# Another order of the work on all engines in the first part of a two-layer attention and expert kernel

**Trace summary.** The page is one execution under the profiler, slowest core; times in us unless marked ns, Lnnn a source line. Parts: engine busy times, 40 slices in busy tenths (PEclk is TensorE's granted clock), DMA queues, the critical chain, the costliest instruction groups (busy, mean ns, idle before and its releaser), DMA issues. The chain is left out here.

```text
span 245.4 us, 4326 instructions; the slowest of 8 cores (239.4 to 245.4 us)
## 1 busy us (share of the span) xinstructions
PE 222.2 (91%) x1590; PEld 165.2 (67%) x1590; DVE 171.7 (70%) x439; ACT 110.7 (45%) x220; POOL 38.5 (16%) x43
## 2 busy tenths in 40 slices
PE   8689719999999999799989999999979999998894
PEld 8577618548865668466667786666758677867793
DVE  5599580169999688705798999823498889387671
ACT  2460756733669631565324423965423442343031
POOL 6660792620000000000000000000010000010000
PEclk9999965559999999979999999999999999999999
DMA  6998897048061070000100000000100000000000
GB/s 121 287 272 253 274 247 222 9 103 295 19 152 51 0 157 17 5 4 0 37 8 1 0 3 5 1 24 1 43 0 3 0 3 3 0 21 3 21 0 24
DMA packets 10141, 16.50 MB, mean 67 GB/s; under 512 B 2024, under 2 KB 7560, under 8 KB 9864
## 3 DMA queue, kind: packets, MB, share of 16 engines
q1 hardware_dynamic: 8856, 14.64, 21.4%
q10 hardware_dynamic: 1264, 1.57, 2.3%
HBM read 12.44 MB, written 2.88 MB: 62 GB/s over the span
## 5 line engine op out<-in xcount | busy, mean ns | idle before, releaser
L1252 PE MATMUL GU<-wgu_h,yT_split 128*128 128x512 f32 (+1 forms) x144 | 53.3, 416 | 0.0
L1272 PE MATMUL Y<-wd,work 128*128 128x256 f32 x136 | 36.7, 394 | 0.5 <-ACT work L689 0.5
L643 ACT ACTIVATE E<-S 128x1024 f32<-128x1024 f32 x30 | 29.9, 1023 | 7.3 <-PE S L1183 5.1
L850 DVE TENSOR_REDUCE mneg<-S 128x4 f32<-128x1024 f32 x26 | 31.2, 1218 | 2.8 <-PE S L1155 2.7
L1252 PEld LDWEIGHTS GU<-wgu_h,yT_split 128*128 128x128 f32 x144 | 27.1, 192 | 7.8 <-issue 1.0
L680 ACT ACTIVATE work<-GU 128x256 f32<-128x256 f32 (+1 forms) x36 | 13.4, 373 | 41.3 <-PE GU L1252 41.3
L1108 PE MATMUL Y<-ones 128*128 128x128 f32 x180 | 28.9, 310 | 1.1 <-DVE ones L770 1.1
L1272 PEld LDWEIGHTS Y<-wd,work 128*128 128x128 f32 x136 | 24.4, 194 | 5.2 <-ACT work L689 1.7
L1252 PE MATMUL GU<-wgu_l,yT_split 128*128 128x512 f32 (+1 forms) x72 | 27.8, 386 | 0.0
L1108 PEld LDWEIGHTS Y<-ones 128*128 128x128 f32 x180 | 25.4, 217 | 3.0 <-DVE ones L770 1.1
L927 DVE SCALAR_TENSOR_TENSOR work<-work,GU 128x256 f32<-128x256 f32 (+1 forms) x36 | 14.5, 401 | 13.0 <-ACT work L680 12.7
(11 more groups left out here) (196 smaller groups left out, 333.7 us busy)
## 6 DMA issues: line engine op xcount, KB each, us to landing
late<-in_w_gu SPq DMA_DIRECT2D x8, 512.0 KB, 9.8
wd<-in_w_d SPq DMA_DIRECT2D x1, 2176.0 KB, 12.3
aug<-rows SPq DMA_DIRECT2D x8, 192.0 KB
late<-in_w SPq DMA_DIRECT2D x1, 1408.0 KB, 9.5
rows<-xs SPq DMA_DIRECT2D x4, 256.0 KB, 4.8
aug<-rows ACTq DMA_DIRECT2D x4, 192.0 KB
taken<-od_sb SPq DMA_DIRECT2D x24, 32.0 KB, 1.9
late<-in_w SPq DMA_DIRECT2D x1, 640.0 KB, 8.6
```

The lines of the kernel that those rows point to most:

```text
L643: act.activation(E[m % 2][:, g0:g0 + 2, :, :].rearrange("p a b c -> p a (b c)"), score_buffer(u, "X", k)[:, :, :], ACT.Exp, scale=float(DH ...
L850: dve.tensor_reduce(dst, score_buffer(u, "H", k)[:, :, :].rearrange("p v (c l) -> p v c l", c=2), AX.X, ALU.max, negate=True).then_inc(s1_ ...
L1252: ins = pe.matmul(GU[m % 2][:, 0:width], b[:, c, :], a[:, at:at + width], start=(i == 0), stop=(i == len(parts) - 1))
L1272: ins = pe.matmul(Y[:, 0:L], hT[m % 3][:, i * P:(i + 1) * P], wd[:, e, :], start=(e == 0), stop=(e == NX - 1))
```

**Timings so far.**

| | us |
|---|---|
| time before, median of 3 runs | 248.17 (247.43 to 248.77) |
| the profiled execution | 247.15 |
| its span on the slowest core | 245.4 (other cores from 239.4) |
| TensorE busy | 222.2 (91% of the span) |
| VectorE (DVE) busy | 171.7 (70%) |
| ScalarE (ACT) busy | 110.7 (45%) |
| GpSimd (POOL) busy | 38.5 (16%) |
| TensorE's granted clock over the span | 0.944 of full |

**Reference program.**

```python
x = x + L0_xattn(layernorm(x), ctx, ctx, gamma)
x = x + L0_ffn(layernorm(x), gate_w, expert_bias, w_gate, w_up, w_down, sw_gate, sw_up, sw_down)
x = x + L1_xattn(layernorm(x), ctx, ctx, W_q, W_k, W_v, W_o)
x = x + L1_ffn(layernorm(x), w1, w2, w3)                 # x: (64, 64, 256), f32

def L0_xattn(q, k, v, gamma):        # q, k, v: (B, 64, 256), the 64 rows split into 8 heads of 8
    qk = einsum('bhdq,bhdl->bhql', qh, kh) / sqrt(8)
    return gamma * einsum('bhql,bhdl->bhdq', softmax(qk), vh)

def L0_ffn(x, ...):                  # 16 experts and a shared one, 128 hidden columns each
    scores = sigmoid(x @ gate_w.T); top 4 of scores + bias, weights renormalised
    return sum_e cw[:, e] * (silu(x @ wg[e].T) * (x @ wu[e].T) @ wd[e].T) + shared

def L1_xattn(XQ, XK, XV, ...):       # projections over the 64 rows, 8 heads of 32 columns
    return proj(W_o, XQ - attention(proj(W_q, XQ), proj(W_k, XK), proj(W_v, XV)))

def L1_ffn(x, w1, w2, w3):           # bitlinear: activations to 8 bits, weights to -1, 0, 1
    return bitlinear(silu(bitlinear(x, w1)) * bitlinear(x, w2), w3)
```

**Patch.** ORDER has new lists for all engines. On the DMA queue unit 0's context (0N1) is issued second, ahead of the weights 0L3, and the router's constants (0I0) fifth. On GpSimd the norms of units 2 and 3 (2A0, 3A0) stand ahead of the subtractions 0U6 to 0U8. On ScalarE the copies of unit 0's keys and values (0C2) move behind 0U3 and the cast 0U6 behind four exponentials. On DVE 0H7 stands ahead of unit 2's parts, and the constants 0I2 ahead of the first operand rows. On TensorE 0K0 comes after 6 fillers instead of 15, 0C2 moves from ahead of 0H0 to the place ahead of 1C2, and there are 109 fillers for unit 0 ahead of its experts' first group instead of 87. The tail of the lists changes in small ways. Two waits of DVE change: a normalised unit may be written once the low part of the one before has been taken (and not only its high part), and the first maxima of a unit wait for the split of the maxima of the one before.

```diff
@@ -48,53 +48,54 @@
 RING = True
 ORDER = {
     "SP": """
-    0N0 0L3 1N0 0N1 2N0 1N1 3N1 0L0 0L1 0I1 3N0 0L9 2N1 0L2 0I0 0L4 0L5 0L6 2A2 0L7 0L8 3A2 0L10 0L11 2A3 1M0
+    0N0 0N1 2N0 0L3 0I0 1N0 0L1 0I1 1N1 0L0 0L9 0L2 2N1 3N1 3N0 0L4 0L5 0L6 0L7 2A2 0L8 3A2 0L10 0L11 2A3 1M0
     2P0 3A3 3P0 1G0 2M0 2G0 3M0 0D25 3G0 1D25 2D25 3D25
     """,
     "POOL": """
-    0I0 0A0 0I1 0I2 0I3 0U0 0U1 1A0 0U2 0U3 0U4 0U5 0U6 0U7 2A0 0U8 3A0 0R0 1R0 0C0 2R0 0D2 1C0 0D17 3R0 1D2 2C0
+    0I0 0A0 0I1 0I2 0I3 0U0 0U1 1A0 0U2 0U3 0U4 0U5 2A0 3A0 0U6 0U7 0U8 0R0 1R0 0C0 2R0 0D2 1C0 0D17 1D2 3R0 2C0
     1D17 2D2 3C0 2D17 3D2 3D17
     """,
     "ACT": """
-    0A2 0K0 0A3 0U0 1A2 0O0 0U1 1K0 1P0 0C2 1A3 1P1 0U2 0U3 0U4 2A2 1C2 0U5 1P2 0U6 3A2 0X0 0X1 0U7 0X2 0X3 0X4
-    0U8 0X5 0X6 0X7 2A3 0G0 0Q0 2K0 0Q1 0R2 0R3 0E0 0E1 3A3 0T0 1X0 1X1 0E2 1X2 1X3 0Q3 1X4 0T1 0Q4 0T2 0Q5 0E3
-    1X5 1X6 0E4 1X7 0T3 0T4 1G0 0E5 0E6 0T5 0T6 0E7 0E8 1R2 2X0 0T7 0T8 2X1 1E0 2X2 2X3 1T0 2X4 2X5 2X6 2X7 1R3
...
+    0A2 0K0 0A3 0O0 1A2 0U0 0U1 1P0 1K0 1A3 1P1 0U2 0U3 0C2 1C2 2A2 0U4 0U5 1P2 0X0 0X1 0X2 0X3 3A2 0U6 0X4 0U7
+    0X5 0X6 0X7 0U8 2A3 0G0 2K0 0Q0 0R2 0Q1 3A3 0R3 0E0 1X0 0E1 0T0 1X1 1X2 0Q3 1X3 0E2 0Q4 0T1 1X4 0Q5 0E3 0T2
+    1X5 1X6 0E4 1X7 1G0 0T3 0T4 0E5 0E6 0T5 0T6 3K0 0E7 2X0 2X1 0E8 2X2 0T7 2X3 0T8 2X4 2X5 1R2 1E0 1R3 1T0 2X6
...
     "DVE": """
-    0I0 0A0 0I1 0A2 0A1 0A3 0I4 0O1 0I3 1A2 1A0 0I2 0H0 0H1 0H2 1A1 0I5 1A3 0H3 0H4 0H5 2A0 0H6 2A2 0H7 0M0 3A2
-    2A1 3A0 1H0 0Q0 1H1 1H2 1H3 1H4 0F0 1H5 0R0 1H6 0R1 1H7 0R2 2A3 1M0 0R4 0R5 0R6 0E0 3A1 0S0 0Y0 0E1 3A3 0Q3
-    0Q4 0E2 0Y1 0Y2 0Q5 2H0 2H1 2H2 0E3 0Y3 0E4 0Y4 2H3 2H4 2H5 0E5 2H6 0Y5 0E6 2H7 0Y6 1F0 2M0 1R0 3H0 1R1 0E7
...
+    0I0 0A0 0I1 0A1 0A2 0A3 0I2 0I4 0O1 1A2 1A0 0H0 0H1 0H2 0H3 0H4 1A1 0I3 0I5 1A3 0H5 0H6 0H7 2A2 2A0 0M0 2A1
+    3A0 3A2 1H0 1H1 1H2 1H3 0Q0 1H4 0F0 1H5 0R0 1H6 0R1 1H7 2A3 3A1 1M0 0R2 3A3 0R4 0R5 0E0 0R6 0Y0 0S0 0Q3 0E1
+    0Q4 0Y1 2H0 0E2 0Q5 0Y2 2H1 2H2 0E3 0Y3 0E4 0Y4 2H3 2H4 2H5 0E5 2H6 2H7 0E6 0Y5 0Y6 2M0 3H0 1F0 1R0 0E7 0Y7
...
     "PE": """
-    0W0 0W1 0W2 0W3 0W4 0W5 0W6 0W7 0W8 0W9 0W10 0W11 0W12 0W13 0W14 0K0 0W15 0W16 0W17 0O0 0W18 0O1 0W19 1K0
-    0W20 0W21 0W22 0C2 0H0 0H1 0W23 0W24 0W25 0W26 0W27 0H2 0W28 0H3 0W29 0W30 0H4 0W31 0W32 0H5 0W33 0W34 0W35
-    0W36 0W37 0W38 0W39 0W40 0H6 0W41 0W42 0H7 0W43 0W44 1C2 0W45 0W46 0W47 0W48 0W49 0W50 0W51 0W52 0W53 0W54
-    0W55 0M0 0W56 0W57 0X0 0X1 0X2 0W58 0W59 0W60 0W61 0X3 0V0 0X4 0X5 0V1 0X6 0X7 0W62 1H0 0V2 1H1 1H2 0V3 1H3
-    1H4 0W63 0W64 0G0 1H5 1H6 0W65 0W66 0W67 0W68 0W69 0W70 0W71 1H7 0W72 0W73 0W74 0W75 2K0 0W76 0W77 0W78 0W79
-    0W80 0W81 0R1 0W82 0W83 0W84 0R3 1M0 0S0 0W85 0W86 0E0 0E1 0W87 0W88 0W89 0T0 1X0 1X1 0E2 1X2 0Z0 1X3 1V0
-    1X4 0T1 2H0 1V1 0T2 0Z1 2H1 2H2 0E3 0Z2 1X5 1X6 0E4 1V2 1X7 2H3 0T3 0T4 1V3 2H4 2H5 0E5 2H6 0E6 2H7 0Z3 0T5
-    0Z4 0Z5 2M0 0T6 3H0 0E7 0Z6 0E8 1R1 2X0 0T7 2X1 0T8 2X2 1E0 0Z7 2X3 2V0 1T0 2X4 2V1 2X5 2X6 0Z8 2V2 2X7 1Z0
...
+    0W0 0W1 0W2 0W3 0W4 0W5 0K0 0W6 0W7 0W8 0W9 0W10 0W11 0W12 0W13 0W14 0W15 0W16 0W17 0W18 0W19 0W20 0W21 0W22
+    0W23 0W24 0O0 0O1 0W25 0W26 0W27 0W28 1K0 0W29 0W30 0W31 0H0 0H1 0W32 0W33 0W34 0W35 0W36 0W37 0H2 0H3 0W38
+    0H4 0W39 0W40 0H5 0W41 0W42 0H6 0W43 0W44 0H7 0W45 0W46 0W47 0W48 0W49 0W50 0W51 0W52 0W53 0C2 1C2 0W54 0W55
+    0W56 0W57 0W58 0W59 0W60 0W61 0W62 0W63 0W64 0M0 0W65 0W66 0W67 0W68 0X0 0X1 0X2 0W69 0W70 0W71 0W72 0X3 0V0
+    0X4 0X5 0V1 0X6 0X7 0W73 0W74 1H0 0V2 1H1 1H2 0V3 1H3 1H4 0W75 0W76 0G0 1H5 0W77 1H6 0W78 0W79 0W80 0W81
+    0W82 0W83 1H7 0W84 0W85 0W86 0W87 2K0 0W88 0W89 0W90 0W91 0W92 0W93 0R1 0W94 0W95 0W96 0W97 0W98 1M0 0W99
+    0W100 0W101 0R3 0W102 0W103 0W104 0W105 0W106 0W107 0S0 0W108 0E0 1X0 0E1 0T0 1X1 1X2 0Z0 0E2 1X3 2H0 1V0
+    0T1 1X4 1V1 2H1 0Z1 2H2 0E3 0T2 1X5 1X6 0E4 1V2 1X7 2H3 0Z2 1V3 2H4 2H5 0T3 0T4 0E5 2H6 2H7 0E6 0Z3 0Z4 2M0
+    3H0 0T5 0T6 3K0 0Z5 0E7 2X0 2X1 0E8 2X2 0T7 2X3 2V0 0T8 2X4 2V1 2X5 1R1 0Z6 2V2 0Z7 1E0 0Z8 1R3 1T0 2X6 2X7
+    1Z0 1E1 0C3 2V3 0C4 1T1 3H1 1E2 0C6 1E3 0C7 2C2 1T2 1T3 0C10 1Z1 1Z2 1E4 1Z3 2R1 3H2 1E5 2R3 1T4 3H3 3H4 1Z4
...
@@ -826,7 +827,7 @@
                 if k == 1:
                     dve.wait_ge(a_rs.sem, a_rs.at(u))
                     if u > 0:
-                        dve.wait_ge(xh_ready.sem, xh_ready.at(u - 1))
+                        dve.wait_ge(low_ready[0].sem, low_ready[0].at(u - 1))
                     dve.tensor_scalar(xn[:, :], xr[u][:, :], a_mv[:, 0:1], a_rstd[:, 0:1], ALU.subtract, ALU.mult)\
                        .then_inc(xn_ready.sem, 1)
                 if k in (2, 3):
@@ -845,6 +846,8 @@
 
             def head_slot(u, k):
                 s, g0 = k // 2, 2 * (k % 2)
+                if k == 0 and u > 0:
+                    dve.wait_ge(mhl_ready.sem, mhl_ready.at(u - 1))
                 dve.wait_ge(s1_ready.sem, s1_ready.at(u, k))
                 dst = mneg[:, :, :].rearrange("p c (g s) -> p g c s", g=4)[:, g0:g0 + 2, :, s]
                 dve.tensor_reduce(dst, score_buffer(u, "H", k)[:, :, :].rearrange("p v (c l) -> p v c l", c=2),
```

More of the change, by code:

```diff
@@ L58 @@
     "ACT": """
-    0A2 0K0 0A3 0U0 1A2 0O0 0U1 1K0 1P0 0C2 1A3 1P1 0U2 0U3 0U4 2A2 1C2 0U5 1P2 0U6 3A2 0X0 0X1 0U7 0X2 0X3 0X4
-    0U8 0X5 0X6 0X7 2A3 0G0 0Q0 2K0 0Q1 0R2 0R3 0E0 0E1 3A3 0T0 1X0 1X1 0E2 1X2 1X3 0Q3 1X4 0T1 0Q4 0T2 0Q5 0E3
-    1X5 1X6 0E4 1X7 0T3 0T4 1G0 0E5 0E6 0T5 0T6 0E7 0E8 1R2 2X0 0T7 0T8 2X1 1E0 2X2 2X3 1T0 2X4 2X5 2X6 2X7 1R3
-    1E1 2G0 0C3 1E2 1T1 1E3 0C5 1T2 0C6 1T3 1E4 2C2 1T4 1E5 2R2 3K0 1T5 2R3 1E6 0D11 1E7 1T6 1E8 1T7 1T8 2E0 2E1
-    2T0 0D12 2T1 0D14 0D16 2E2 3X0 3X1 2E3 3X2 3X3 2T2 0D24 2T3 3X4 2E4 3X5 3X6 2E5 1C3 3X7 2T4 3G0 1C5 2E6 1C6
@@ L64 @@
-    2T5 3C2 2T6 2E7 2E8 2T7 3R2 2T8 3E0 3E1 3T0 3R3 2C3 1D11 3E2 3T1 1D12 2C5 3E3 2C6 3T2 1D14 1D16 3E4 3T3 3E5
-    3T4 3E6 3T5 3E7 3T6 3E8 3T7 1D24 3T8 2D11 2D12 2D14 3C3 2D16 3C5 3C6 2D24 3D11 3D12 3D14 3D16 3D24
+    0A2 0K0 0A3 0O0 1A2 0U0 0U1 1P0 1K0 1A3 1P1 0U2 0U3 0C2 1C2 2A2 0U4 0U5 1P2 0X0 0X1 0X2 0X3 3A2 0U6 0X4 0U7
+    0X5 0X6 0X7 0U8 2A3 0G0 2K0 0Q0 0R2 0Q1 3A3 0R3 0E0 1X0 0E1 0T0 1X1 1X2 0Q3 1X3 0E2 0Q4 0T1 1X4 0Q5 0E3 0T2
+    1X5 1X6 0E4 1X7 1G0 0T3 0T4 0E5 0E6 0T5 0T6 3K0 0E7 2X0 2X1 0E8 2X2 0T7 2X3 0T8 2X4 2X5 1R2 1E0 1R3 1T0 2X6
@@ L66 @@
+    2X7 1E1 0C3 2G0 1T1 0C5 1E2 0C6 1E3 2C2 1T2 1T3 1E4 2R2 1E5 2R3 1T4 1T5 1E6 1E7 1T6 0D11 1T7 1E8 2E0 1T8
+    0D12 2T0 0D14 2E1 0D16 3X0 3X1 2E2 3X2 2T1 3X3 0D24 2E3 3X4 3X5 2T2 2T3 3X6 1C3 3X7 2E4 2E5 1C5 2T4 3G0 1C6
+    2E6 3C2 2T5 2T6 2E7 2E8 2T7 2T8 3R2 3E0 3E1 3T0 3R3 2C3 1D11 3E2 3T1 1D12 3T2 2C5 1D14 2C6 1D16 3E3 3E4 3T3
+    3E5 3T4 3E6 3T5 3E7 3T6 3E8 3T7 2D11 1D24 3T8 2D12 2D14 3C3 2D16 3C5 3C6 2D24 3D11 3D12 3D14 3D16 3D24
     """,
     "DVE": """
-    0I0 0A0 0I1 0A2 0A1 0A3 0I4 0O1 0I3 1A2 1A0 0I2 0H0 0H1 0H2 1A1 0I5 1A3 0H3 0H4 0H5 2A0 0H6 2A2 0H7 0M0 3A2
@@ L69 @@
-    2A1 3A0 1H0 0Q0 1H1 1H2 1H3 1H4 0F0 1H5 0R0 1H6 0R1 1H7 0R2 2A3 1M0 0R4 0R5 0R6 0E0 3A1 0S0 0Y0 0E1 3A3 0Q3
-    0Q4 0E2 0Y1 0Y2 0Q5 2H0 2H1 2H2 0E3 0Y3 0E4 0Y4 2H3 2H4 2H5 0E5 2H6 0Y5 0E6 2H7 0Y6 1F0 2M0 1R0 3H0 1R1 0E7
-    0Y7 0E8 0Y8 1R2 1E0 1Y0 0J0 0C0 0C1 1R4 1R5 1R6 1E1 1Y1 3H1 1E2 1Y2 0C4 1E3 1Y3 2F0 0C6 2R0 3H2 2R1 1E4 1Y4
-    0C7 0C9 0C10 0D0 0D3 1E5 0D4 1Y5 0D5 0D9 0D6 0D7 0D8 2R2 2R4 2R5 2R6 1E6 1Y6 3H3 1E7 3H4 1Y7 3H5 1E8 1Y8 3H6
-    3H7 2E0 2Y0 1J0 1C0 2E1 3M0 2Y1 1C1 0D12 0D13 0D14 0D15 0D16 0D17 2E2 2Y2 0D18 0D23 0D19 0D20 0D21 0D22 2E3
@@ L74 @@
-    2Y3 0D25 2E4 2Y4 2E5 2Y5 1C4 2E6 2Y6 1C6 1C7 1C9 3F0 1C10 2E7 3R0 2Y7 1D0 3R1 1D3 2E8 1D4 2Y8 1D9 1D5 1D6
-    3R2 1D7 1D8 2J0 2C0 3E0 3Y0 2C1 3E1 3R4 3R5 3R6 3Y1 3E2 2C4 3Y2 1D12 1D13 3E3 2C6 3Y3 1D14 1D15 1D16 1D17
-    3E4 1D18 3Y4 1D19 2C7 1D20 2C9 1D21 3E5 1D22 2C10 3Y5 2D0 1D23 2D3 2D4 2D9 2D5 3E6 2D6 3Y6 2D7 2D8 3E7 3Y7
+    0I0 0A0 0I1 0A1 0A2 0A3 0I2 0I4 0O1 1A2 1A0 0H0 0H1 0H2 0H3 0H4 1A1 0I3 0I5 1A3 0H5 0H6 0H7 2A2 2A0 0M0 2A1
+    3A0 3A2 1H0 1H1 1H2 1H3 0Q0 1H4 0F0 1H5 0R0 1H6 0R1 1H7 2A3 3A1 1M0 0R2 3A3 0R4 0R5 0E0 0R6 0Y0 0S0 0Q3 0E1
@@ new lines @@
+    0Q4 0Y1 2H0 0E2 0Q5 0Y2 2H1 2H2 0E3 0Y3 0E4 0Y4 2H3 2H4 2H5 0E5 2H6 2H7 0E6 0Y5 0Y6 2M0 3H0 1F0 1R0 0E7 0Y7
+    1R1 0E8 0Y8 1R2 1E0 1Y0 0J0 0C0 1R4 1R5 0C1 1R6 1E1 1Y1 0C4 3H1 1E2 1Y2 0C6 1E3 0C7 1Y3 0C9 2F0 0C10 2R0 0D0
+    2R1 0D3 1E4 0D4 1Y4 0D5 0D9 0D6 3H2 2R2 0D7 1E5 2R4 1Y5 2R5 2R6 3H3 3H4 1E6 0D8 1Y6 3H5 1E7 1Y7 3H6 3H7 1E8
+    1Y8 2E0 2Y0 3M0 0D12 0D13 1J0 1C0 0D14 0D15 1C1 0D16 2E1 0D17 2Y1 0D18 0D19 0D23 0D20 0D21 0D22 2E2 2Y2 2E3
+    2Y3 0D25 2E4 2Y4 1C4 2E5 2Y5 1C6 2E6 1C7 2Y6 1C9 1C10 1D0 3F0 2E7 1D3 2Y7 2E8 1D4 2Y8 1D9 1D5 3R0 1D6 1D7
@@ L77 @@
+    1D8 3R1 3R2 2J0 2C0 3E0 3Y0 2C1 3E1 3R4 3R5 3R6 3Y1 3E2 3Y2 2C4 1D12 1D13 1D14 1D15 2C6 1D16 1D17 3E3 1D18
+    3Y3 1D19 2C7 1D20 1D23 2C9 3E4 1D21 3Y4 1D22 3E5 3Y5 2C10 2D0 2D3 2D4 2D5 2D9 2D6 3E6 2D7 3Y6 2D8 3E7 3Y7
     3E8 3Y8 3J0 3C0 1D25 2D12 3C1 2D13 2D14 2D15 2D16 2D17 3C4 2D18 2D23 2D19 2D20 2D21 2D22 3C6 3C7 3C9 2D25
-    3C10 3D0 3D3 3D4 3D9 3D5 3D6 3D7 3D8 3D12 3D14 3D13 3D15 3D16 3D17 3D18 3D23 3D19 3D20 3D21 3D22 3D25
```

(21 more changed lines are left out.)

**Estimate beforehand.** Early bound: TensorE idle 6.6 us behind unit 0's maxima, then half clock; later TensorE nearly full. Gains of 4 us at the router's copy, about 2 at the combine weights; sum 3 to 4.5 us less, 248.2 to 244.3 us (240.5 to 248.5).

**After the run.** Change in run time: +1.0%.

| | before | after |
|---|---|---|
| median | 248.05 us (20 runs) | 250.98 us (20 runs) |
| ratio after/before | | 1.0102, 95% interval 1.0067 to 1.0138 |
| profiled execution | 247.15 us | 250.91 us |
| its span, slowest core | 245.4 us | 249.0 us |
| mean of its eight spans | 242.6 us | 244.8 us |

The account below looks back on a forecast made before the run.

Parts of the forecast that it names:

- The last maximum would come ahead of unit 2's parts: Unit 0's attention on DVE: the eighth score buffer, read only at 30.95 us, no longer waits behind unit 2's low part.
- the transposed scores would start at 33 instead of 37.2 us: TensorE in unit 0's attention: with the maxima earlier, the transposed scores start at 33 instead of 37.2 us.
- The clock would stay full: TensorE at unit 0's transposed scores: projections and 20 fillers bridge the 6.6 us gap, so full clock instead of 0.50.
- ScalarE would set the pace and the values end 8 us earlier: Unit 0's attention: exponentials (1.02 us each) and weight casts set the pace; unit 0's values end some 8 us earlier.
- The last GpSimd subtraction would be 2 us earlier: Ahead of the weight load issued at 49.88 us: the subtraction it waits for comes only 2 us earlier.
- The router's copy would come at 60.6 us: ScalarE behind the absolute sums, which start at 57.5 us: router's copy at 60.6 instead of about 64.6 us, 4 us gained.
- From the router on TensorE's work would be unchanged: From the combine weights on: TensorE is nearly full and its work unchanged, with about 2 us gained there.
- The way to the other side that the prediction named: Weight subtractions behind more exponentials finish 2 us later, delaying later loads, and the clock still falls: 250 us; slower had chance 0.13.

**Why the prediction was wrong.**

**The main cause.** The change starts unit 0's exponentials 3.6 us earlier (34.1 instead of 37.7 us, mean of the cores), and then lets ScalarE stand in the middle of them. Unit 3's context cast needs the buffer that unit 2's rows leave. Those rows now leave late, because ScalarE casts them behind both key and value copies (the high part at 32.17 instead of 29.44 us on the slowest core, the low part at 32.62 instead of 31.06), and they travel longer, because the DMA queue issues another 512 KB of weights ahead of them: the low part took 10.2 us to landing instead of 6.2. ScalarE waits 3.6 us, until 42.83 us, with four exponentials and the last three weight casts behind it. Before, it waited 2.7 us at the same step, but ahead of the exponentials, in time in which they waited for the maxima anyway. From the fourth to the fifth exponential it is 6.1 us instead of 2.0 (means), and of the 3.6 us won 0.5 us is left at the router's transposition (62.3 against 62.7 us). With unit 2's context cast ahead of the copies and its rows ahead of those weights, all else as changed, the stop was gone, the first expert came 3.4 us earlier and the mean of the eight spans was 240.0 to 242.2 us in five runs, against 242.5 to 244.9 us in 29 runs of the kernel before on the same chip. The time was 0.982 of the time before (0.974 to 0.991, from only two of the five runs) instead of 1.010. With the cast alone moved the stop stayed (4.3 to 6.5 us), with the rows alone moved on the queue it fell to 1.4 us on the mean, and the first expert came 1.6 us earlier. The Trainium skill, DMA: Bandwidth & Descriptors, in the part on queues, rings and completion order, states that on each of the DMA engines the descriptors are consumed in ring order; by that rows behind a weight load wait for it, and the traces agree: issued behind the weights at 32.62 us the low part took 10.2 us to landing (8.3 to 11.4 us over the cores), issued ahead of them at 32.17 us it took 4.8 us (4.4 to 6.4 us).

**The second part: fillers, and sums, behind the router.** Behind the router's transposition (of y) TensorE has 15 fillers ahead of the first expert instead of 5. Timelines of the slowest core, before and after:

```profile
64.39 0.83 PE L1108 MATMUL Y<-ones 128*128 128x128 f32 x6
...
65.19 0.62 PE L1233 MATMUL S<-gw,yT 128*128 128x16 f32 x4
...
66.08 0.69 PE L1108 MATMUL Y<-ones 128*128 128x128 f32 x4
...
66.67 0.35 PE L1252 MATMUL GU<-wgu_h,yT_split 128*128 128x256 f32 x1
```

```profile
62.37 1.28 PE L1111 MATMUL Y<-ones 128*128 128x128 f32 x10
...
63.69 0.38 PE L1170 MATMUL S<-ident,mhl 128*32 128x128 f32 x2
...
63.91 0.83 PE L1111 MATMUL Y<-ones 128*128 128x128 f32 x6
...
64.58 0.52 PE L1236 MATMUL GU<-gw,yT 128*128 128x16 f32 x4
...
64.94 1.58 PE L1111 MATMUL Y<-ones 128*128 128x128 f32 x12
...
66.36 0.28 PE L1124 MATMUL S<-wabs,ones 128*128 128x3 f32 x2
...
66.51 0.47 PE L1111 MATMUL Y<-ones 128*128 128x128 f32 x2
...
66.73 0.36 PE L1255 MATMUL GU<-wgu_h,yT_split 128*128 128x256 f32 x1
```

(A filler is two instructions in these rows.) There is no bracket on them: TensorE waits for nothing, each instruction follows the one before it. From that transposition to TensorE's first expert matmul it takes 2.5 us before and 4.6 us after, the same on each of the eight cores. It was 4.6 us, on a few cores up to 5.3, in every experiment with the 15 fillers, and 2.5 us in the one that had the old lists up to the first expert. That turns the 0.5 us still won into 1.6 us lost. With ScalarE's absolute sums moved ahead of a copy that waited for TensorE, they were done 3.5 us ahead of their use, and the 4.6 us stayed; so TensorE's list is enough to hold the first expert. But it isn't alone: in the changed kernel the last sum ends at 65.64 us and would itself hold the first expert to about 66.0 instead of 66.7 us. By this estimate fewer fillers alone would give back some 0.7 of the 2.1 us; that was not tried.

**The third: one core's second stretch at half clock.** On the slowest core the clock fell again, from 75.9 to 86.1 us, after unit 2's first head slot, moved ahead of 1V0 and 0T1, had waited 1.4 us for its rows (from 72 to 76 us TensorE was busy for 2.60 us):

```profile
74.27 0.50 PE L1158 MATMUL S<-aug 24*128 24x256 f32 x4 [1.40 <-DMA aug<-rows]
```

The tanh of unit 0's ninth expert group came there at 104.9 us instead of 97.9 to 102.3 us on the others. Another core with as little work in that stretch (4.75 us of matmuls in 70 to 76 us, against 4.53) kept the full clock. With the slot moved back no core fell there, and the ratio went from 1.010 to 1.004, with intervals that overlap slightly; the mean of the spans did not fall, so this is a cost of the metric's slowest core. Of the seven other kernels profiled with the slot at its early place, three had one core of eight fall, from 74 to 80 us on and for 3.4 or 10.2 us, one had four, and three had none. The Trainium skill, TensorE: Matmul & The Clock Gate, Part 1, puts the half rate down to a monitor of how busy the engine has been recently. The trace agrees in that the fall came behind the gaps; what decides between two cores with like work stays open.

**Step by step.**

- The last maximum would come ahead of unit 2's parts and the transposed scores would start at 33 instead of 37.2 us: right (33.77 us on the slowest core, 3.6 us earlier on the mean).
- The clock would stay full: wrong. VectorE's copy of the turned maxima still stands behind unit 2's low part, TensorE stood 3.2 us until 33.77 us, and the clock was 0.50 from 35.0 to 52.0 us. Before it was 0.50 for 23.9 us on this core, so part of it came.
- With the clock, ScalarE would set the pace and the values end 8 us earlier: wrong, and this is the step that failed. The sum counted exponentials and weight casts alone; the wait of unit 3's context cast (3A2), which the change puts among them, was left out of it. That term measured 3.6 us on the slowest core, and 4.1 us between the fourth and the fifth exponential on the mean (6.1 against 2.0). The quotient sums were copied at 52.5 instead of 54.5 us, 0.8 us earlier on the mean.
- The last GpSimd subtraction would be 2 us earlier: wrong in sign. The load behind it was issued 2.3 us later, 3.0 us on the mean.
- The router's copy would come at 60.6 us, bounded by the sums: it came at 63.36 us, right behind the sums. The bound was named, but it came to bind by ScalarE's order (2K0, a copy that waits for TensorE, ahead of the sums) and not by the load: on one core the weights had landed at 55.6 us and the sums started at 58.8 us.
- From the router on TensorE's work would be unchanged: wrong ahead of the first expert, where ten more fillers stand behind the router's transposition (4.6 instead of 2.5 us); behind the first expert right but for the second stretch (176.4 and 176.9 us from the first tanh to the end, means).
- The way to the other side that the prediction named, subtractions 2 us late behind more exponentials, the clock falling all the same, 250 us, is close to what happened, though the late load itself was not what held the first expert.

**What to carry to other kernels.**

When a step moves within an engine's list, price the wait that it carries and not only its work: a wait that ran beside another one for nothing costs in full once it stands among the work that it holds up, and it is shortened at its source, here with a cast and an issue placed earlier, one on ScalarE and one on the DMA queue. Fillers belong where the engine would stand idle, and no further: ahead of an instruction that is already due, each one is a delay. With eight cores and the slowest one counted, look at the mean of the cores beside the slowest, to tell a common loss from one core's bad turn.

**What the runs showed of the hardware.**

- A higher granted clock went with a slower kernel. The mean clock of the profiled execution's cores is 0.957 after and 0.952 before, its mean span 244.8 against 242.6 us. With unit 2's context cast moved on ScalarE alone the time at half clock was 15.8 us on the mean instead of 20.9, and the mean span of the profiled execution stayed (244.7 us).
- VectorE's subtraction of 128x32 elements took 2.26 us (L865 at 26.55 us) while GpSimd's subtraction of 128x1024 ran from 26.40 us; the same operation for unit 1 took 0.19 us with GpSimd idle (at 63.36 us). Both kernels show it (2.28 us at 33.30 us before); that GpSimd is the cause was not tried apart.
